# A fused two-layer sequence kernel: in the first attention, the carry stays in PSUM, the own-token term is folded into the scaled values, and small operations change engine

### What is the reference?

```python
cross  = einsum('bnw,hw->bhn', x, k1) + p1       # p1, p2: sums of sines of the position
diag   = einsum('bnw,hw->bhn', x, k2)
extra  = einsum('bnw,hw->bhn', x, k3)
values = einsum('bnw,hwa->bhna', x, value_weight)
cexp = lambda z: exp(clip(z, -20, 20))[..., None]
cross, diag, extra, p2e = cexp(cross), cexp(diag), cexp(extra), cexp(p2)
num = cumsum(cross * values, axis=2) * p2e * extra + values * diag
den = cumsum(cross, axis=2) * p2e * extra + diag
y   = einsum('bhna,hwa->bnw', num / den, output_weight)
x   = layernorm(x + y)
logits = x @ Wr + br;  expert = argmax(logits);  max_prob = max(softmax(logits))
```

### Which lines change?

- The carry (`base_ps`) gets two PSUM banks of its own; VectorE adds it from there, and ScalarE's copy to SBUF is gone. To make room the values have two PSUM banks instead of four, so half h of tile t waits until ScalarE has scaled half h of tile t - 1.
- The own-token term: ScalarE scales by gain = cross + diag / (p2e * extra), so tile t needs only the sum up to tile t - 1; tile 0 needs no addition. `front_both` is left for three tiles.
- The weights: the position term p1 and the router's bias are added in PSUM by a product with the identity; one clip reads all of it; exp(diag - p2 - extra) replaces exponentials, product and reciprocal. GpSimd does the subtractions, the gain, the running sums of the weights and their total, VectorE no longer.
- The routing: GpSimd makes the one-hot; VectorE reads logits and counts in PSUM, with intermediate results there too; the running counts stay in one tile.
- The order: in TensorE's pass the logits of the next sequence and the carry come earlier, and the value products are interleaved one by one with the output products; `weights_base` goes from the end of a pass to the head of the next. Five passes instead of three are peeled ahead of the loop.

The core of the diff:

```diff
-        bank = [... psum_tensor(f"a_bank{i}", [P, 512], F32)) for i in range(8)]
-        v_ps, t_ps, misc, y_ps = bank[0:4], bank[4:6], bank[6], bank[7]
+        bank = [... psum_tensor(f"a_bank{i}", [P, 512], F32)) for i in range(6)]
+        base_ps = ctx.enter_context(nc.psum_tensor("a_base", [P, HA], F32))
+        v_ps, t_ps, misc, y_ps = bank[0:2], bank[2:4], bank[4], bank[5]
...
 TensorE, front_logits:
+    nc.tensor.matmul(misc[:, 0:3 * T * H], keep.ident[:], p1[:].rearrange("p t k -> p (t k)"), start=True, stop=False, ...)
 TensorE, front_values:
-    need(pe, sem("v2_ready"), 8 * s.b + 2 * t + h - 3)
-    nc.tensor.matmul(v_ps[2 * (t % 2) + h][:], xT[s.par][:, t, :], wv[:, 512 * h:512 * h + 512],
+    need(pe, sem("v2_ready"), 8 * s.b + 2 * t + h - 1)
+    nc.tensor.matmul(v_ps[h][:], xT[s.par][:, t, :], wv[:, 512 * h:512 * h + 512],
 TensorE, back_base:
-    need(pe, sem("turn_taken"), 8 * s.b)
+    need(pe, sem("o_sum"), 4 * s.b)
...
 ScalarE, front_own:
-    need(act, sem("s1_ready"), 4 * s.b + t - 1)
+    if t == 0:
+        need(act, sem("o_sum"), 4 * (s.b - 2) + 1)
+    else:
+        need(act, sem("s1_ready"), 3 * s.b + (0, -1, 1)[t - 1])
+    dst = s1[s.par][:, 0, :] if t == 0 else v2[t % 2][:]
...
-    ... activation(v2[t % 2][...], v_ps[2 * (t % 2) + half][...], ACT.Copy, scale=dg[s.par][:, t, h:h + 1])
+    ... activation(dst[...], v_ps[half][...], ACT.Copy, scale=gain[s.par][:, t, h:h + 1])
...
 GpSimd:
-    nc.gpsimd.tensor_tensor(s1[s.par][:, t, :], q[:, t, :], v2[t % 2][:], ALU.add)
+    nc.gpsimd.tensor_tensor(s1[s.par][:, t, :], q[:, t - 1, :], v2[t % 2][:], ALU.add)
+def front_gap(s):
+    z[:, :, H:2 * H] = z[:, :, H:2 * H] - p2 - z[:, :, 2 * H:3 * H]      (two tensor_tensor)
+def front_gain(s):
+    c = ez[s.par][:, :, 0:H]
+    nc.gpsimd.tensor_tensor(gain[s.par][:], c, ez[s.par][:, :, H:2 * H], ALU.add)
+    for t in range(T):
+        nc.gpsimd.tensor_tensor(qc[:, t + 1, :], qc[:, t, :], c[:, t], ALU.add)
+    nc.gpsimd.tensor_tensor(sumc[:], qc[:, 0:T, :], gain[s.par][:], ALU.add)
+def route_one(s):
+    nc.gpsimd.tensor_copy(idxf[:], idx[:, :, 0])
+    for t in range(T):
+        nc.gpsimd.tensor_scalar(oh[:, t, :], keep.iota[:], idxf[:, t:t + 1], None, ALU.is_equal)
 GpSimd, order of a pass:
-    both 0, rstd, sum 1, both 1, sum 2, sum 3, both 2, both 3, scatter
+    one-hot, sum 1, both 1, rstd, sum 2, gap, both 2, gain, sum 3, both 3, scatter
...
 VectorE, weights:
-    own.did(v.tensor_tensor(z[:, :, 0:H], lg_ps[:, :, 0:H], p1[:], ALU.add))
-    own.did(v.tensor_scalar(z[:, :, H:3 * H], lg_ps[:, :, H:3 * H], -LIMIT, LIMIT, ALU.max, ALU.min))
-    v.tensor_scalar(z[:, :, 0:H], z[:, :, 0:H], -LIMIT, LIMIT, ALU.max, ALU.min)
+    v.tensor_scalar(z[:], lg_ps, -LIMIT, LIMIT, ALU.max, ALU.min)
-    (front_gains: gt, reciprocal of gt, dg, qc, sumc: eight operations)
 VectorE, back_add:
-    v.tensor_tensor(o[t % 2][:], base[:], s1[s.par][:, t, :], ALU.add)
+    v.tensor_tensor(o[t % 2][:], base_ps[:], s1[s.par][:, t, :], ALU.add)
 VectorE, route_slots:
-    slots_of(v, own, keep, runs, keep.run, oh, before_ps, total_ps, sel, slotf)
+    for t in range(T - 1):
+        own.did(v.tensor_tensor(runs[:, t + 1, :], total_ps[:, t, :], runs[:, t, :], ALU.add))
+    own.did(v.tensor_tensor(sel_ps, before_ps, runs[:], ALU.add))
+    own.did(v.tensor_tensor(runs[:, 0, :], total_ps[:, T - 1, :], runs[:, T - 1, :], ALU.add))
+    v.tensor_tensor(sel[:], sel_ps, oh[:], ALU.mult).then_inc(sem("count_read"), 1)
```

More of the change, by code:

```diff
@@ L40 @@
 LIMIT = 20.0
-A_OWN = 72
+A_OWN = 42
 C_OWN = 86
@@ L180, in sb @@
             return ctx.enter_context(nc.sbuf_tensor(name, shape, dt))
-        bank = [ctx.enter_context(nc.psum_tensor(f"a_bank{i}", [P, 512], F32)) for i in range(8)]
-        v_ps, t_ps, misc, y_ps = bank[0:4], bank[4:6], bank[6], bank[7]
+        bank = [ctx.enter_context(nc.psum_tensor(f"a_bank{i}", [P, 512], F32)) for i in range(6)]
+        base_ps = ctx.enter_context(nc.psum_tensor("a_base", [P, HA], F32))
+        v_ps, t_ps, misc, y_ps = bank[0:2], bank[2:4], bank[4], bank[5]
         lg_ps = misc[:, 0:3 * T * H].rearrange("p (t k) -> p t k", t=T)
         cb_ps = misc[:, 0:H]
+        den_ps = misc[:, 64:64 + T * H].rearrange("p (t h) -> p t h", t=T)
         rl_ps = misc[:, 0:T * E].rearrange("p (t e) -> p t e", t=T)
@@ L197, in attention_one @@
         xtok = [sb(f"xtok{i}", [P, T, W]) for i in range(2)]
-        p1 = sb("p1", [P, T, H])
-        ep2 = sb("ep2", [P, T, H])
+        p1 = sb("p1", [P, T, 3 * H])
+        p2 = sb("p2", [P, T, H])
         z = sb("z", [P, T, 3 * H])
[L201 to L205, removed]
+        ez = [sb(f"ez{i}", [P, T, 2 * H]) for i in range(2)]
+        gain = [sb(f"gain{i}", [P, T, H]) for i in range(2)]
+        qc = sb("qc", [P, T + 1, H])
         sumc = sb("sumc", [P, T, H])
@@ L257, in peeled @@
                 step(at(k), [0 <= k + 1 - n < NB for n in range(5)])
-            for k in range(first, 3):
+            for k in range(first, 5):
                 peeled(k)
-            with eng.Fori(0, NB // 2 - 2) as i:
+            with eng.Fori(0, NB // 2 - 3) as i:
                 if own:
                     own.enter(i, A_OWN)
-                for s in steps(i, 4):
+                for s in steps(i, 6):
                     step(s.back(), [True] * 5)
             if own:
-                own.leave(NB // 2 - 2)
+                own.leave(NB // 2 - 3)
             for k in range(NB - 1, NB + 3):
@@ L421, in route_count @@
                     pe.wait_ge(sem("oh_ready"), s.b + 1)
+                    pe.wait_ge(sem("rsh_ready"), s.b + 1)
                     pe.wait_ge(sem("cbase_read"), upto(s.b + 4))
+                    pe.wait_ge(sem("lg_read"), upto(s.b + 5))
                     nc.tensor.matmul(before_ps, keep.tri[:], oh[:], start=True, stop=True)
@@ L428, in step @@
                         front_values(s, 0, 1)
+                    if on[2]:
+                        back_base(s.back(), 0)
+                    if on[1]:
+                        weights_base(s)
                         front_values(s, 1, 0)
                     if on[2]:
-                        back_base(s.back(), 0)
                         back_base(s.back(), 1)
+                    if on[3]:
+                        back_out(s.back(2), 2)
                     if on[1]:
@@ L435, in step @@
                     if on[3]:
-                        back_out(s.back(2), 2)
                         back_out(s.back(2), 3)
+                    if on[0]:
+                        front_logits(s.ahead())
                     if on[1]:
                         front_values(s, 2, 0)
+                    if on[2]:
+                        back_turn(s.back(), 0)
+                    if on[1]:
+                        front_values(s, 2, 1)
                     if on[4]:
@@ L461, in step @@
                         route_logits(s.back(2))
+                    if on[0]:
+                        front_values(s.ahead(), 0, 0)
                     if on[2]:
@@ L479, in _ @@
                                          ).then_inc(sem("sine_ready"), 1)
[L480 to L486, removed]
                 def front_exp(s):
-                    act.wait_ge(sem("lg_read"), s.b + 1)
+                    act.wait_ge(sem("zd_ready"), s.b + 1)
                     need(act, sem("vp_ready"), 8 * (s.b - 1))
-                    nc.scalar.activation(ez[s.par][:], z[:], ACT.Exp).then_inc(sem("ez_ready"), 1)
+                    need(act, sem("sumc_ready"), s.b - 1)
+                    nc.scalar.activation(ez[s.par][:], z[:, :, 0:2 * H], ACT.Exp).then_inc(sem("ez_ready"), 1)
                 def front_own(s, t, half):
+                    if t == 0 and half == 0:
+                        act.wait_ge(sem("gain_ready"), s.b + 1)
                     if t == 0:
-                        act.wait_ge(sem("dg_ready"), s.b + 1)
-                    need(act, sem("s1_ready"), 4 * s.b + t - 1)
+                        need(act, sem("o_sum"), 4 * (s.b - 2) + 1)
+                    else:
+                        need(act, sem("s1_ready"), 3 * s.b + (0, -1, 1)[t - 1])
+                    dst = s1[s.par][:, 0, :] if t == 0 else v2[t % 2][:]
                     act.wait_ge(sem("vp_ready"), 8 * s.b + 2 * t + half + 1)
@@ L500, in front_own @@
                         h = H // 2 * half + k
-                        ins = nc.scalar.activation(v2[t % 2][:, h * A:(h + 1) * A], v_ps[2 * (t % 2) + half][:, k * A:(k + 1) * A],
-                                                   ACT.Copy, scale=dg[s.par][:, t, h:h + 1])
+                        ins = nc.scalar.activation(dst[:, h * A:(h + 1) * A], v_ps[half][:, k * A:(k + 1) * A],
+                                                   ACT.Copy, scale=gain[s.par][:, t, h:h + 1])
                     ins.then_inc(sem("v2_ready"), 1)
@@ L537, in step @@
                         front_own(s, 2, 1)
+                    if on[0]:
+                        front_exp(s.ahead())
                     if on[2]:
```

(114 more changed lines are left out.)

105 lines of the change are left out of this document (33 added, 72 removed).

### What did one profiled run look like?

The page is one execution under the profiler, slowest core; times in us unless marked ns, Lnnn a source line. Parts: engine busy times, 40 slices in busy tenths (PEclk is TensorE's granted clock), DMA queues, the critical chain, the costliest instruction groups (busy, mean ns, idle before and its releaser), DMA issues. The chain is left out here.

```text
span 2581.7 us, 49760 instructions
## 1 busy us (share of the span) xinstructions
PE 2096.5 (81%) x14284; PEld 1360.5 (53%) x14284; DVE 1814.2 (70%) x5026; ACT 1562.8 (61%) x3460; POOL 773.2 (30%) x612
## 2 busy tenths in 40 slices
PE   7576767677659299989999989899998899949886
PEld 5355555545637155555555555555555555526553
DVE  6799898989821277777778767777777678733366
ACT  3544545454324188877888778788887788812221
POOL 5555655655600112212211221122112210000066
PEclk9778778787879599999999999899999999979999
DMA  2330000000046222112201220122022101034332
GB/s 79 118 118 24 26 28 24 24 24 25 29 157 197 74 58 62 36 38 67 62 23 50 67 58 28 51 66 58 18 61 66 49 26 53 10 110 161 134 97 87
DMA packets 83431, 164.16 MB, mean 64 GB/s; under 512 B 11428, under 2 KB 39076, under 8 KB 80884
## 3 DMA queue, kind: packets, MB, share of 16 engines
q1 hardware_dynamic: 73844, 142.35, 17.5%
q0 software_dynamic: 8192, 16.79, 2.0%
q10 hardware_dynamic: 1152, 2.10, 0.2%
HBM read 110.23 MB, written 58.31 MB: 65 GB/s over the span
## 5 line engine op out<-in xcount | busy, mean ns | idle before, releaser
L1581 DVE CUSTOM_DVE_ANT_0 c_sums<-c_s,bias 128x512 f32<-128x512 f32 x1024 | 673.9, 687 | 200.6 <-PE c_s L1319 154.5
L1469 ACT ACTIVATE c_sums<-c_sums,c_low 128x512 f32<-128x512 f32 x1024 | 733.1, 739 | 39.0 <-DVE c_low L1581 27.9
L1328 PE MATMUL c_turned<-ident,c_sums 128*128 128x128 f32 x4096 | 656.1, 284 | 66.2 <-ACT c_pT L1176 31.5
L1328 PEld LDWEIGHTS c_turned<-ident,c_sums 128*128 128x128 f32 x4096 | 513.8, 146 | 229.3 <-ACT c_pT L1176 85.9
L1176 ACT COPY c_pT<-c_turned 128x512 f32<-128x512 f32 x768 | 454.5, 592 | 181.7 <-PE c_turned L1328 167.0
L1319 PE MATMUL c_s<-c_kst,c_qst 72*128 72x512 bf16 x1024 | 408.9, 400 | 45.6 <-DMA c_qst<-parts_d 27.2
L1341 PE MATMUL c_o<-c_pT,c_vst 128*32 128x256 f32 x4096 | 334.5, 399 | 0.7 <-ACT c_pT L1176 0.7
L1176 DVE COPY c_pT<-c_turned 128x512 f32<-128x512 f32 x256 | 176.7, 690 | 147.6 <-PE c_turned L1328 141.3
L501 ACT ACTIVATE v<-a_bank,dg 128x64 f32<-128x64 f32 x1024 | 217.2, 378 | 28.5 <-DVE q L697 14.9
L1268 POOL TENSOR_TENSOR c_rstd<-c_ve,minus_half 128x4 f32<-128x4 f32 x32 | 33.1, 1034 | 656.9 <-DVE c_ve L122 656.9
L1319 PEld LDWEIGHTS c_s<-c_kst,c_qst 72*128 72x128 bf16 x1024 | 104.6, 102 | 236.9 <-issue 146.9
(11 more groups left out here) (254 smaller groups left out, 2894.8 us busy)
## 6 DMA issues: line engine op xcount, KB each, us to landing
c_kst<-parts_d SPq DMA_DIRECT2D x48, 384.0 KB
c_qst<-parts_d SPq DMA_DIRECT2D x48, 384.0 KB
parts_d<-c_parts SPq DMA_DIRECT2D x32, 384.0 KB
d_w<-in_wd SPq DMA_DIRECT2D x24, 384.0 KB, 3.1
b_w<-in_wb SPq DMA_DIRECT2D x24, 321.0 KB, 3.4
bias_d<-line_d SPq DMA_DIRECT2D x16, 448.0 KB
bias<-bias_d SPq DMA_DIRECT2D x1, 7168.0 KB, 21.9
b_x<-xs_d SPq DMA_DIRECT2D x24, 256.0 KB, 2.6
```

Of the source, the lines that this page charges most:

```text
L1328: mm = nc.tensor.transpose(pT_ps[n % 2][:, c, :], sums[n % BUFS][:, c * P:(c + 1) * P], keep.ident[:])
L1469: nc.scalar.activation(sums[b][:], sums[b][:], ACT.Exp, bias=low[b][:], scale=-1.0).then_inc(sem("exp_done"), 1)
L1581: v.tensor_tensor_reduce(sums[n % BUFS][:], s_ps[n % BANKS][:], bias, 1.0, 3.0e38, ALU.add, ALU.min, low[n % BUFS][:]).then_inc(sem("low_r ...
```

### What were the times without the change?

| | us |
|---|---|
| time, median of 3 runs | 2504.85 |
| span of the profiled execution | 2581.7 |
| VectorE busy in the span | 1814.2 |
| ScalarE busy | 1562.8 |
| GpSimd busy | 773.2 |
| TensorE busy | 2096.5 |

### What happened to the run time?

Run time went down by 3.8%.

The kernel takes 2406.86 us (median of 4 runs, 2405.52 to 2411.25) where it took 2504.18 beside them: a ratio of 0.9615, 95% interval 0.9601 to 0.9628, or 97 us less. The profiled execution itself took 2405.52 us; its span is 2403.7.

A forecast was written before the change was run, and what follows sets the result against it. VectorE was taken to bound the first attention's sixteen passes; a pass falling from 40.87 to 36 us saves 4.9 us, sixteen times 78 us, nothing elsewhere, giving 2426 us, with 2385 to 2475 in eight of ten cases.

The forecast's parts named there:

- VectorE paces the first attention: In the sixteen passes of the first attention, VectorE sets the pace: busy 58.05 of 65 us, much of it waiting on SBUF.
- VectorE's work: In one pass of the first attention, VectorE's work was to fall from about 36.5 us to 24 to 25.
- two waiting operations that go and a clip that replaces three: On VectorE, L680 and L154 go, one PSUM clip replaces L664 and its two neighbours: about 6.2 us a pass saved.
- The carry's four additions: On VectorE, four carry additions read PSUM, at no more than 1.4 us instead of 1.8: 1.7 us saved.
- The new pass: One pass of the first attention was to take 36 us instead of 40.87: 4.9 us saved.
- the two value banks: At the head of a pass, products wait for ScalarE to scale the half before: 3 to 4 us new VectorE idle.
- the carry waits for GpSimd's last sum: In each pass, more new VectorE idle was expected at this wait, with no size of its own given.
- GpSimd was sized well: In each pass, GpSimd gives up one long addition and takes about thirteen tiny ones: some 24 to 26 us, with waits.
- sixteen times the saving: Over all passes of the first attention, 4.9 us saved sixteen times: 78 us, and nothing elsewhere.
- The rival: Two banks and GpSimd's longer chain make a ring of 42 us a pass, kernel 2520 us; chance of slower 0.09.

### Why was the prediction right, and where its sum was off?

**The cause.** The forecast was that VectorE paces the first attention and that the change frees it from operations that wait for SBUF beside GpSimd. That held. In twelve full passes (one sequence each) VectorE's busy time fell from 37.23 to 26.22 us a pass, and the pass from 40.86 to 32.70: 98 us, the whole gain. Putting the chain of small operations on the attention weights (exponents, gain, running sums) alone back on VectorE brought the kernel to 2482.8 us, 76 of the 97 us; putting the carry, the sum of the rows above, alone back into SBUF to between 2466 and 2484 in three of four runs (2508 in the fourth); both together to 2580.4, above the kernel before. So the two parts are worth 11.8 us a pass, and the rest of the change, with them undone, loses 3.6 of it. Four more additions of 128x64 on VectorE cost 32 us more with SBUF operands (1186 ns each) than with one operand in PSUM (214 ns).

**VectorE's work.** Forecast: some 12 us a pass less, 24 to 25 left. Measured: 11.0 less, 26.22 left. One part of the sum, 6.2 us for two waiting operations that go and a clip that replaces three, leaves out two of those three: by their rows it is 6.8. The carry's four additions gave more (2031 to 1213 ns over the same passes, 3.3 us instead of 1.7). Other SBUF operations took over part of the waiting: the product with the reciprocal went from 1781 to 2040 ns and the norm's application from 340 to 696, 2.5 us a pass together.

**The new pass, the term that was mis-sized.** Forecast: 36 us, which left VectorE idle for 11 to 12 us: some 4.4 as in the old pass, 3 to 4 new for the two value banks, the rest where the carry waits for GpSimd's last sum. Measured: 6.48 us idle. The wait for value products did grow as said, from 2.4 to 5.6 us (waits: us in total over the twelve passes, times, longest us); before:

```profile
DVE vp L697 <- PE a_bank L370: 24.4, 22, 1.9
DVE q L697 <- PE a_bank L370: 4.8, 11, 0.5
```

and after:

```profile
DVE vp L718 <- PE a_bank L371: 55.8, 34, 2.2
DVE q L718 <- PE a_bank L371: 11.3, 11, 1.7
```

The wait for the carry, 3 to 4 us of the forecast, did not come: no idle time ahead of the four additions, 0.0. GpSimd was sized well (25.91 us, forecast 24 to 26), but among the waits listed for VectorE none is for GpSimd: it holds VectorE back through SBUF, inside VectorE's busy time. Not priced at all was TensorE's clock, 0.79 before and 0.91 after. With the chain of the weights back on VectorE it fell to 0.82 though TensorE's order was unchanged, so it follows VectorE's delays; filling TensorE's longest wait in that kernel with useless transposes gave back 1.26 of its 4.8 us a pass. How much of the 8.2 us that the change saved a pass came by way of the clock was not tried.

**The number of passes.** Forecast: sixteen times the saving. It came in twelve, between the fourth and the sixteenth pass; the fourth began 6.1 us later than before (144.10 instead of 138.03). The input of an early pass is issued behind the stores of the bias table (bias_d), on the same queue, and these end at the same instant in both kernels; the timeline after:

```profile
57.91 36.20 SPq L308 DMA_DIRECT2D bias_d<-line_d  x12
...
94.15 2.93 SPq L281 DMA_DIRECT2D xT<-in_xT  x1
...
100.83 1.01 PE L360 MATMUL a_bank<-p,ident 128*128 128x192 f32 x2 [23.75 <-DMA xT<-in_xT]
```

and before:

```profile
93.96 2.99 SPq L282 DMA_DIRECT2D xT<-in_xT  x1
...
100.65 1.94 PE L363 MATMUL a_bank<-wk,xT 128*128 128x48 f32 x8 [5.73 <-DMA xT<-in_xT]
```

The changed kernel gets to that point sooner and waits 23.75 us there instead of 5.73. The end of the stage, from the sixteenth exponential to the last scatter, is 5.3 us shorter (89.8 to 84.5). So 6.1 - 98.0 - 5.3 = -97.2. The forecast of 2426 us was 19 too high because a pass too long (36 instead of 32.7) outweighed passes too many. That it came so near is in part luck: the two errors work against each other. With the measured pass and all sixteen passes the sum would have given 2374 us, below the stated range.

**The rival.** A ring by way of the two banks and GpSimd's longer chain, as long as the old pass, was the way to the other side. Something of it is real, though whether it is the two banks was not tried: with the weights' chain and the carry put back, what is left of the change takes 44.49 us a pass, 3.6 more than before, with VectorE idle for 9.57. It did not win, because the two parts save more, 11.8 us a pass.

**Open.** Which of the two banks, the order, the folded own-token term and the routing costs or gains was not tried one by one.

### What carries over to other kernels?

An engine's busy time can hold waits: compare the shortest and the longest time of one instruction, and look at what runs beside the long ones. Where VectorE sets the pace next to long GpSimd operations, read one operand from PSUM or move a short operation to GpSimd itself, even if GpSimd ends up as busy (25.91 us a pass here, VectorE 26.22). Count such waits for the chain and not line by line: a short operation that waits out an addition spares the next one that wait, and a later one meets the next addition. What an operand in SBUF costs depends on which operations fall together: with the carry back in SBUF most passes took 40 to 41.5 us and two took under 32. A gain of a pass is worth that gain times the passes that nothing else holds.

### What did the runs show of the hardware?

- A GpSimd addition of 128x1024 takes about 2.35 us where it meets no VectorE operation on SBUF operands, and up to 3.45 where it does. The contention goes both ways.
- A tensor_scalar from SBUF to SBUF with per-row scalars meets it too (340 ns on average before, 696 after), as does a cast of 128x4 (164 and 765 ns). bn_stats of 128x128 did not: 281 ns in both kernels.
- Most small GpSimd operations are cheap beside the long ones, 0.32 us for 128x64 and 0.22 for 128x16 (medians), but they wait for VectorE too: one of 128x64 took up to 1.31 us in the changed kernel, and 4.76 in the two short passes with the carry in SBUF.
- TensorE's granted clock fell to 0.50 behind a wait of 4.36 us for VectorE, and was 1.00 where 24 transposes filled most of that wait.
- Useless work can pay: these 24 extra transposes a pass took the kernel from 2482.8 to 2466.0 us.
